# A four-layer graph network on one core: the one-hot loads of the last edge stage are issued by ScalarE instead of SyncE

## The diff under test

In the loop of the last edge stage the load of the one-hot tile goes from SyncE's program to ScalarE's, with the same wait for `z`, ahead of ScalarE's own copies of the step. SyncE keeps the spread values, the late maps and the output stores; a semaphore increment that nothing waits for stands between its wait and its DMA.

```diff
                     T, q, n = edge_step(m, k)
                     u, v = k % 2, (k // STEPS) % 2
                     if on(n):
-                        sp.wait_ge(s_l3["z"], due(n - 1))
-                        sp.dma_start(OHB[u], ones_at[bass.ds(n, 1), :, :].rearrange("a p e -> (a p) e")).then_inc(s_o3[u], 16)
                         sp.wait_ge(s_l3["mul"], due(n - 1))
+                        sp.sem_inc(s_passed, 1)
                         sp.dma_start(AREP[u], va_rows[bass.ds(T, 1), row_of(q), :].to_broadcast([128, EC])).then_inc(s_ar[u], 16)
                     if q == 6 and active(T + 1, G):
                         sp.wait_ge(s_l3["un"], due(T))
@@ -1326,7 +1325,10 @@
             with act.Else():
                 def edges3(m, k):
                     T, q, n = edge_step(m, k)
-                    v = (k // STEPS) % 2
+                    u, v = k % 2, (k // STEPS) % 2
+                    if on(n):
+                        act.wait_ge(s_l3["z"], due(n - 1))
+                        act.dma_start(OHB[u], ones_at[bass.ds(n, 1), :, :].rearrange("a p e -> (a p) e")).then_inc(s_o3[u], 16)
                     if q == 1 and active(T + 1, G):
                         act.wait_ge(s_l3["z"], due(T * STEPS))
                         nc.scalar.copy(PARTS[1 - v][:, 0], YR[:, :, gsl(T + 1)]).then_inc(s_l3["c1"], 1)
```

## What the kernel has to compute

```python
h = jnp.maximum(_layernorm(x), 0.0); x = x + _L0_gnn_ref(h, adj, ...)   # degree-normalised graph convolution
h = jnp.maximum(_layernorm(x), 0.0); x = x + _L1_gnn_ref(h, adj, adj, ...)  # continuous-filter convolution over edges
h = jnp.maximum(_layernorm(x), 0.0); x = x + _L2_gnn_ref(h, adj, ...)   # gated update
h = jnp.maximum(_layernorm(x), 0.0); x = x + _L3_gnn_ref(h, adj, ...)

def _L3_gnn_ref(x, adj, W, b):
    W1, W2 = W[:d], W[d:]
    p = jnp.einsum('bnd,do->bno', x, W1 - W2)
    q = jnp.einsum('bnd,do->bno', x, W2)
    pre = p[:, :, None, :] + q[:, None, :, :] + b
    h = jax.nn.relu(pre) * adj[..., None]
    return jnp.max(h, axis=2)
```

## Where the time went without the edit

| what | value |
|---|---|
| median of three runs | 1534.04 us |
| profiled execution, its own time | 1529.74 us |
| profiled execution, span | 1528.0 us |
| VectorE busy over the span | 1161.1 us (76%) |
| TensorE busy over the span | 1267.8 us (83%) |
| ScalarE busy over the span | 788.5 us (52%) |
| 1200 to 1300 us: VectorE, TensorE, ScalarE busy | 93.18, 88.06, 10.71 us |
| 1200 to 1300 us: DMA share, rate | 0.76, 254 GB/s |

### Profiler output for the unedited kernel

The page is one execution under the profiler, slowest core; times in us unless marked ns, Lnnn a source line. Parts: engine busy times, 40 slices in busy tenths (PEclk is TensorE's granted clock), DMA queues, the critical chain, the costliest instruction groups (busy, mean ns, idle before and its releaser), DMA issues. The chain is left out here.

```text
span 1528.0 us, 21168 instructions
## 1 busy us (share of the span) xinstructions
PE 1267.8 (83%) x4996; PEld 631.8 (41%) x5028; DVE 1161.1 (76%) x2395; ACT 788.5 (52%) x1196; POOL 585.0 (38%) x537
## 2 busy tenths in 40 slices
PE   3465553999999999999999659999658888888887
PEld 2354442333333333333333336544443444434443
DVE  4698883788888888888877567333537999999997
ACT  2344463788888888888888347533660101101010
POOL 0556554444454454544444232266331212112120
PEclk9667586999999999999999989999789999999999
DMA  9110212444454454545544000000016787777876
GB/s 242 34 34 23 65 52 70 159 164 169 158 171 159 167 165 161 170 157 170 171 163 154 1 1 0 0 1 0 0 36 226 241 267 246 259 249 238 263 250 199
DMA packets 119043, 208.41 MB, mean 136 GB/s; under 512 B 19444, under 2 KB 57208, under 8 KB 118984
## 3 DMA queue, kind: packets, MB, share of 16 engines
q1 hardware_dynamic: 116008, 203.15, 40.5%
q10 hardware_dynamic: 2976, 4.59, 1.1%
HBM read 165.32 MB, written 38.17 MB: 133 GB/s over the span
## 5 line engine op out<-in xcount | busy, mean ns | idle before, releaser
L649 POOL TENSOR_TENSOR WORK<-WORK 128x1024 f32<-128x1024 bf16 x96 | 206.0, 2145 | 262.9 <-DVE WORK L897 262.9
L1473 PE MATMUL PS<-WORK,WT 128*128 128x512 f32 x448 | 219.0, 611 | 0.0
L914 DVE SCALAR_TENSOR_TENSOR WORK<-PS,COLB,WORK 128x1024 f32<-128x1024 f32 x112 | 143.7, 1283 | 57.2 <-PE PS L1473 56.5
L1483 PE MATMUL PS<-WORK 128*128 128x512 f32 x384 | 182.1, 597 | 3.5 <-POOL WORK L649 3.5
L1076 DVE SCALAR_TENSOR_TENSOR WORK<-PS,WORK 128x1024 f32<-128x1024 f32 x112 | 136.7, 1221 | 35.3 <-PE PS L1653 13.5
L1648 PE MATMUL PS<-identb,WORK 128*128 128x512 bf16 x576 | 141.4, 382 | 23.6 <-DVE WORK L1076 13.7
L1653 PE MATMUL PS<-WORK 128*128 128x512 bf16 x544 | 138.0, 382 | 17.5 <-DMA WORK<-one_hots 15.2
L1153 ACT ACTIVATE WORK<-X,STAT 128x128 f32<-128x128 f32 (+1 forms) x256 | 105.4, 485 | 90.6 <-DVE STAT L779 89.9
L1212 ACT COPY WORK<-PS 128x1024 f32<-128x1024 f32 x112 | 113.3, 1012 | 74.3 <-PE PS L1483 65.6
L897 DVE TENSOR_TENSOR WORK<-AT,WORK 128x1024 bf16<-128x1024 f32 x96 | 119.5, 1245 | 31.0 <-DMA WORK<-neighbour_rows 30.3
L714 POOL TENSOR_TENSOR WORK<-YR,WORK 128x1024 f32<-128x1024 bf16 (+1 forms) x16 | 39.8, 2490 | 250.4 <-ACT WORK L1332 250.3
(11 more groups left out here) (211 smaller groups left out, 2201.5 us busy)
## 6 DMA issues: line engine op xcount, KB each, us to landing
WORK<-neighbour_rows SPq DMA_DIRECT2D x224, 512.0 KB, 4.0
one_hots<-WORK SPq DMA_DIRECT2D x112, 256.0 KB, 2.1
WORK<-one_hots SPq DMA_DIRECT2D x112, 256.0 KB, 3.8
WORK<-adj_dram SPq DMA_DIRECT2D x32, 256.0 KB, 3.2
WORK<-YR SPq DMA_DIRECT2D x16, 256.0 KB, 3.8
out_dram<-X SPq DMA_DIRECT2D x16, 256.0 KB, 4.4
late_maps<-WORK SPq DMA_DIRECT2D x16, 192.0 KB
WORK<-late_maps SPq DMA_DIRECT2D x32, 64.0 KB, 3.1
```

What stands on the lines that cost most here:

```text
L649: nc.gpsimd.tensor_tensor(plain(OHV[u]), plain(OHB[u]), by_slot(AA[v][:, (q // 3) * 256:(q // 3 + 1) * 256], 2, 4), ALU.mult).then_inc(s_l ...
L914: nc.vector.scalar_tensor_tensor(M[w], bank(3, 2), b2c, GS[w], ALU.add, ALU.mult).then_inc(s_l1["prod"], 1)
L1473: last = mm(bank(3 + g), WT[:, W2, :], SP[w][:, g, :], start=True, stop=True)
L1483: last = mm(bank(5 + g), g4(RS[v], (q // 3) * 2 + g), OHV[w][:, g * GC:(g + 1) * GC], start=True, stop=True)
```

## A guess before measuring

The prediction took VectorE to bound the last edge stage. From 1534.0 us it took off 9 us of waits for TensorE and added 3 us of waits for spread values, giving 1528 us, range 1516 to 1546 us.

## On the chip

Change in run time: +1.1%.

| | before | after |
|---|---|---|
| median (4 runs each) | 1533.78 us (1531.06 to 1540.7) | 1551.53 us (1550.08 to 1552.91) |
| ratio | | 1.0109, 95% interval 1.0073 to 1.0144 |
| span of the profiled execution | 1528.0 us | 1550.9 us |
| last edge stage, start of the first multiply to start of the last | 1147.5 to 1517.7: 370.2 us | 1151.2 to 1539.8: 388.6 us |

The kernel became 17.8 us slower. The two profiled executions differ by 22.9 us: 18.4 us lie inside the stage that was changed, and 3.7 us in front of it, where the code is the same; the first multiply of the stage starts anywhere between 1145.9 and 1152.9 us in the eight kernels of this document. Stage times are therefore compared by their length.

The account below looks back on a forecast made before the run.

Parts of the forecast that it names:

- Most of the 9.7 us that VectorE waits for TensorE: Last edge stage: late one-hots cause VectorE's waits for TensorE, 9.7 us over 112 steps; asking earlier from ScalarE saves 9.
- the price of the late-map loads that hold SyncE: Last edge stage, once per seven steps: late-map loads hold SyncE about 2.2 us, delaying one-hots; TensorE had stood 1.33 us.
- The sharing: Last edge stage: one-hots sharing the DMA engines with spread values, instead of following them, lengthens some VectorE waits, 3 us.
- ScalarE's own waits: Last edge stage, ScalarE's program: its waits delay one step of seven by about half a microsecond, mostly hidden by VectorE.
- The strongest way to the other side: Last edge stage: sharing delays spread values 0.3 us in 75 steps, adding 22 us against 9 saved, giving 1547 us.

## Review

### Why the prediction was wrong

**The outcome.** Forecast was 1528 us, 6 less than before, in a range of 1516 to 1546; measured were 1551.5 us, 17.8 more, a ratio of 1.0109 (1.0073 to 1.0144). The change was in the last edge stage, where every group of seven steps (slots 0 to 6) loads two things per step: one-hot tiles (256 KB) for TensorE and spread edge values (512 KB) for VectorE. The main cause is not in the loads but in what stands behind them in ScalarE's program. Once per group ScalarE casts a remainder that GpSimd waits for. Put behind the request for slot 3's one-hots, this cast must sit out that request's wait for TensorE; GpSimd's wait for the cast rose from 16.2 to 45.1 us between 1160 and 1500 us. Two runs show the size: the kernel before with ScalarE's new waits alone, and no load moved, took 1546.8 us (1.0092, 1.0058 to 1.0126), and the changed kernel with this cast moved up by one slot took 1537.9 us (1.0044, 1.0017 to 1.007), 13.7 us less. Moving the cast gave back 11.5 of the 18.4 us by which the profiled stage had grown; the 6.9 us left are about what the new order of the requests costs by itself, 7.7 us with a single queue. The sum of the prediction had terms for waits only; that VectorE's operations could get longer was not in it.

**Most of the 9.7 us that VectorE waits for TensorE were to go away, 9 us.** This failed. The wait between 1160 and 1500 us was 8.8 us before and 10.0 after. The prediction read a row in which TensorE stood 1.33 us for one-hots as the price of the late-map loads that hold SyncE. The timeline of the kernel before shows another order:

```profile
1323.52 0.33 SPq L518 DMA_DIRECT2D WORK<-one_hots  x1
...
1328.83 0.49 PE L1661 MATMUL PS<-WORK 128*128 128x256 bf16 x3 [1.33 <-DMA WORK<-one_hots]
...
1329.54 0.36 SPq L518 DMA_DIRECT2D WORK<-one_hots  x1
...
1333.18 1.46 PE L1653 MATMUL PS<-WORK 128*128 128x512 bf16 x5
```

The tile that TensorE waited for is slot 6's, asked for at 1323.52, ahead of the late maps. The tile that they delay, slot 0's at 1329.54, is used at 1333.18 without a wait here, and between 1160 and 1500 us every wait of VectorE for TensorE is for line 1664, the matmuls of slot 6. Asking earlier for slot 0's tile could take nothing off them, and slot 6's could hardly be asked for earlier: TensorE worked from its buffer, in slot 4, until about 1323.2. In the changed kernel TensorE stood longer for slot 6's tile, up to 2.6 us in one piece (22.4 us in 14 waits, 14.4 in 15 before), and four times its granted clock then fell to 0.50, the level of 1.2 GHz; the four waits of VectorE behind that make 7.8 of the 10.0 us. With the cast moved up, VectorE's wait for TensorE fell from 8.8 to 4.7 us over the whole stage. That is not the forecast gain shown, as it also fell, to 6.5 us, where ScalarE only waited and no load was moved.

**The sharing was to make the waits for spread values grow by 3 us in all.** The direction was right, the size was not: over the stage they rose from 11.6 to 22.4 us. The runs split the cause. With one queue and only the order of two requests per group changed the wait was 23.7 us and the time 1542.8 us (1.0046, 1.002 to 1.0071). With two queues and the old order it was 9.9 us, or 13.1 with the cast moved up. So it is the order, and not a second queue as such: 256 KB asked for ahead of, or together with, 512 KB whose margin was already used up. The Trainium skill, "DMA: Bandwidth & Descriptors", section "Issuing engines are not separate DMA queues", says that DMAs started by different engines run on the same 16 DMA engines and interleave. The trace agrees: the one-hots' packets went to a queue of their own, and still the spread values landed later, 4.6 us after issue for 4.2, and after 4.2 us again with the old order held in two queues.

**ScalarE's own waits were to delay one step of seven by about half a microsecond, mostly hidden by VectorE.** This is the step that cost most. It put the delay too low and its price at nothing: GpSimd got the cast 2.1 us later per group (28.9 us over 14), and the waits alone cost 13.0 us. ScalarE was busy for 11% of the stretch, so a wait of 2 us there looked free; but its cast releases GpSimd's subtraction of 2.1 us, and that is not free at every moment. If it starts with VectorE's multiply, which reads PSUM and one SBUF tile, 1.22 of its microseconds cost nothing. If it starts a little later it runs beside maxima whose inputs are both in SBUF, and these stand until it has ended: with ScalarE's waits alone one of them took 2.23 us instead of 0.42 and VectorE's busy time in the stage rose from 350.0 to 366.4 us, with no more idle time. The Trainium skill, "SBUF — State Buffer", section "Who interferes with whom", states it so (DVE is VectorE): "A DVE instruction with two SBUF inputs contends with a GpSimd instruction that reads SBUF"; the later one is blocked until the first has ended, and an instruction with one SBUF input is not. The trace agrees on both: the maximum, which started later, ended 0.28 us after the subtraction, and the multiply never took more than 1226 ns in any kernel.

**The strongest way to the other side** was 1547 us, by spread values late by 0.3 us in 75 steps, 22 us in all. The sign and nearly the time came out, but that is luck, for the reason did not: the later spread values alone give 7 to 8 us (the run with one queue and the new order), and ScalarE's waits, which no rival of the forecast had, alone 13. The two together come to more than the change cost (0.46% and 0.92% against 1.09%). The stage itself was 370 us long and not 355, which bears little on this.

**What stays open.** In the changed kernel's own profile the stage lost 4.7 us in longer operations and 12.8 in waits, while moving the cast gave back 5.0 and 6.0. So the collision alone does not explain what the late cast costs there. Of the 6.0 us, 5.3 are waits for TensorE, and about 4 of these lie behind falls of the granted clock to 0.50, of which that profile has four and the one with the cast moved up two; there were also only two with the cast still late and GpSimd's second subtraction left out. As each count is of one execution, whether the late cast brings these falls is not shown. Leaving out that subtraction gave back 11.6 us of VectorE's work but by the medians only 7 us of time, since the wait for spread values rose to 28.8 us: work that is saved seems to end in front of late spread values. The 6.4 us that remain to the kernel with the cast moved up are within the spread (1.0069, 1.0036 to 1.0102, against 1.0044, 1.0017 to 1.007). Whether a third buffer of spread values would take the waits away was not tried.

### What to carry to other kernels

Before a DMA request goes to an idle engine, list what that engine does after it in its program, and who waits for that: the request's wait is inherited by everything behind it, and an engine at 11% can release the work that collides with the bottleneck. Where a transfer has no margin left, do not let another be asked for ahead of it, in the same queue or in another. And check for each idle row which request it belongs to, by the slot and the time of issue, before a saving is put on it.

### What was not expected of the hardware

A wait for GpSimd does not appear as idle time of VectorE but as a longer instruction: the same maximum over 256 elements takes 425 ns alone and a mean of 1164 ns in the run with ScalarE's waits alone (32 occurrences, 37.2 us for 13.6; 13 of them took 2.2 to 2.4 us). In this stage a maximum of slot 6 (line 1097) was already stretched before the change, from 424 ns at its shortest to a mean of 1638 ns, where it ran beside GpSimd's first subtraction.

A second queue by itself did not make transfers faster or slower here: in the old order spread values landed after 4.2 us in one queue and in two, and one-hots after 3.8 and 4.0 us.

After a wait of 2.56 us of TensorE in the changed kernel the granted clock was 0.50 for 3.4 us, and slot 6's matmuls, three at a time, took 0.82 to 0.85 us instead of 0.49. It did not follow every such wait: with the cast moved up a wait of 2.57 us was followed by matmuls of 0.50 us.
